# Two instructions in place of five for the factors of the last stage of a two-layer graph network, one core

## The chip, the cores and the metric

One core of one Trainium2 chip runs the whole program. The metric is device time in microseconds (us) of one execution, the median over several; lower is better.

## The reference, cut to what matters

50,000 nodes with 128 features, 50,000 edges sorted by target, two layers. The first layer (attention) leaves a node table x. The second, which the change touches, is this (the normalisation and ReLU in front of it give h):

```python
mask = sigmoid(relu(h[row] @ W1[:d] + h[col] @ W1[d:] + b1) @ W2 + b2)[:, 0]
seg_sum = segment_sum(mask, row, n)
w = mask / (seg_sum[row] + 1e-09)
agg = segment_sum(w[:, None] * h[col], row, n)
deg = segment_sum(ones_like(mask), row, n)
out_emb = where((deg > 0)[:, None], 0.5 * h + 0.5 * agg, h)
x = x + relu(out_emb @ Wl + bl)
```

So a node needs three sums over its edges: mask times h (128 values), mask (1 value) and the count of edges (1 value). Its output takes 0.5 / (sum of masks) as factor of the first, and 1 or 0.5 as factor of its own h.

## The kernel before, in words

Five engines run in parallel, each in its own program order, and meet at semaphores: TensorE (PE) multiplies, VectorE (DVE) and ScalarE (ACT) do elementwise work, GpSimd (POOL) issues indirect DMAs, SyncE (SP) issues plain DMAs. The program is a sequence of stages; three matter here.

**attention (from L917, about 567 to 1600 us).** First layer, in 28 chunks of 14 edges per partition. It also clears the table `sums` in HBM, which holds a row of 130 values per node: 128 for the messages, then the sum of masks (column D, D = 128) and the count (column D + 1). The source is a tile `zeros` of 14 times 130 values per partition, set once at L1034 by a memset whose end releases SP (`set_up`); SP then issues the first loads of the stage, and one clearing DMA per chunk (L1010).

**messages (from L1383, about 1650 to 2960 us).** Second layer, again 28 chunks. DVE builds `msg`, 130 values per edge: h times mask (L1600), the mask (L1599, a copy of 14 values per partition), and a constant 1 (L1547, set once). PE adds up edges with the same node inside a chunk (L1679), ACT copies the result out (L1633), and POOL adds the rows into `sums` by indirect DMAs that accumulate (L1464). Near its end SP fetches the first ten chunks of node rows for the next stage ahead (class `Ahead`).

**nodes_out (from L1689, about 2960 us to the end).** The update of the nodes, in 40 chunks: 39 of 128 partitions by 10 node rows, and a tail of 80 rows. There are ten buffers (`NB_OUT`) for each tile of a chunk. In program order, for chunk c:

- SP loads the chunk's rows of `sums` into `total` (L1715) and, from chunk 10 on, its node rows into `x1` (L1717). It issues these for chunk c + 8 in the turn in which it stores chunk c (L1720). Ahead of the loads it waits until the store that used the buffer has landed (that of chunk c - 2), ahead of the store until DVE has finished chunk c (`res_done`).
- DVE, `scales`: five small operations make the chunk's factors in `small`. Columns 128 and 129 of an `x1` row hold the scale and bias of the normalisation.
- ACT, `norm` (L1800): ten operations make relu(x * scale + bias), already times 1 or 0.5, into `mixed`; it waits for `biased`, which the last of the five raises, and raises `norm_done`.
- DVE, `mix` (L1733): ten operations add total * (0.5 / sum) to it.
- PE transposes `mixed` (`turn_over`, L1836), ACT copies it out of PSUM (`turn`, L1793), PE multiplies by Wl (`multiply`, L1827), DVE adds the bias bl (`finish`, L1742), and then takes the ReLU and adds x (`settle`, L1750).

The ten rows of a partition go through `mix` to `finish` in four groups of 3, 3, 3 and 1. The order of DVE's work is written out by hand (L1771 to L1783): a turn settles chunk `prev`, then for each group g mixes group g of chunk prev + 2, does part g of `scales` for chunk prev + 4, and finishes group g of chunk prev + 1. The five small operations lie in parts 0 to 2; between the parts DVE waits on its own semaphore `step`, twice per chunk (`STEPS = 2`):

```python
if part == 0:    # L1758, L1759
    s0 = (a[D] + 1e-9) * 2.0
    s1 = min(a[D + 1], 1.0) * -0.5
elif part == 1:  # L1762, L1763
    s3 = 1 / s0
    s2 = s1 + 1.0
elif part == 2:  # L1768
    s4, s5 = x[D:HW] * s2
```

ACT's turn for chunk c begins with the wait for `biased` of chunk c + 2; then it alternates `turn` of chunk c and `norm` of chunk c + 2, group by group.

Of the kernel before, what the change touches and what calls it, by code (L numbers as in the profile page):

```python
# [21 lines left out]
ALU = mybir.AluOpType  # L22
# [3 lines left out]
P = 128  # L26
N = 50000
E = 50000
D = 128
# [8 lines left out]
EC = 14  # L38
T = 2 * EC * -(-E // (P * 2 * EC))
# [22 lines left out]
HW = D + 2  # L62
PAIR = 2 * HW
AGG = D + 2
# [852 lines left out]
def attention(nc, m, k, e, first, by_src, by_dst, pairs, h_rev, sums, joint):  # L917
# [22 lines left out]
    part = m.sb("part", [P, D, SLOTS])  # L940
# [6 lines left out]
    stats = m.sb("at_stats", [P, EC, 6])  # L947
    small = m.sb("at_small", [P, 8, EC])
    turned = [m.sb(f"at_turned{i}", [P, TG, P]) for i in range(2)]
    zeros = m.sb("zeros", [P, EC * AGG])  # L950
    ps_t = m.ps("at_ps_t")
    ps_p = [m.ps(f"at_ps_p{i}") for i in range(2)]
    fades_ps = m.ps("at_fades", 4)
# [9 lines left out]
    zeroed, set_up = m.sem("at_zeroed"), m.sem("at_set_up")  # L963
    step, gaps, fade_done, weight_done, spread = (m.sem("at_step"), m.sem("at_gaps"), m.sem("at_fade"),
                                                  m.sem("at_weight"), m.sem("at_spread"))
# [5 lines left out]
    PUTS = 16 * EC  # L971
    STEPS = 14

    with nc.Block() as block:
# [24 lines left out]
        @block.sync  # L999
        def _(sp):  # L1000

            wait_apart(sp, k.sp_past, set_up, 1)

            def chunk(c, b, turn):
                wait_apart(sp, k.sp_past, ready, c + 1)
                sp.dma_start(dst_rows[b][:, :, :], by_dst[:, bass.ds(c * EC, EC), :]).then_inc(streamed[b], 16)
                if not (isinstance(c, int) and c == 0):
                    store_h(c - 1, 1 - b)
                wait_apart(sp, k.sp_past, picked[b], PICKS * (turn + 1))
                sp.dma_start(sums[bass.ds(c * (P * EC), P * EC), :].rearrange("(p j) f -> p (j f)", p=P),  # L1010
                             zeros[:, :]).then_inc(zeroed, 16)

            def store_h(c, b):
                wait_apart(sp, k.sp_past, norm_done, NT * (c + 1))
                sp.dma_start(h_rev[:, bass.ds((ECHUNKS - 1 - c) * EC, EC), :], h_rows[b][:, :, :]).then_inc(h_out[b], 16)

            edge_chunks(sp, chunk)
            store_h(ECHUNKS - 1, 1)
            sp.dma_start(sums[P * T:P * T + P, :], zeros[:, 0:AGG]).then_inc(zeroed, 16)
            wait_apart(sp, k.sp_past, zeroed, 16 * (ECHUNKS + 1))  # L1020
            for b in range(2):
                wait_apart(sp, k.sp_past, h_out[b], 16 * (ECHUNKS // 2))

        @block.vector
        def _(v):
# [5 lines left out]
            v.memset(joint["head"][:, :], 0.0)  # L1031
            for b in range(2):
                v.memset(out_rows[b][:, :, HW + D:PAIR], 0.0)
            v.memset(zeros[:, :], 0.0).then_inc(set_up, 1)  # L1034
            v.wait_ge(set_up, 1)

            def chunk(c, b, turn):
# [345 lines left out]
def messages(nc, m, k, e, ahead, pairs, h_rev, sums):  # L1383
# [12 lines left out]
    out = [m.sb(f"me_out{i}", [P, EC, AGG]) for i in range(2)]  # L1396
# [16 lines left out]
    msg = m.sb("me_msg", [P, EC, AGG])  # L1413
# [7 lines left out]
    mask = held[:, HF * SLOTS:HF * SLOTS + EC]  # L1421
# [11 lines left out]
    STEPS = 4 + NT  # L1433
# [19 lines left out]
    with nc.Block() as block:  # L1453
# [62 lines left out]
        def _(v):  # L1516
# [27 lines left out]
                v.memset(cross_cnt[b][:, :], 0.0)  # L1544
            for j in range(EC):
                v.tensor_scalar(spill[:, j:j + 1], k.trash[:, :], float(P * (j % 2)), None, op0=ALU.add)
            v.memset(msg[:, :, D + 1:AGG], 1.0).then_inc(set_up, 1)  # L1547
            v.wait_ge(set_up, 1)
            match(0, 0)

            def chunk(c, b, turn, after=True):
                base = c * STEPS

                def at(n):

                    v.wait_ge(step, base + n)


                wait_past(v, scanned, c)
                v.wait_ge(ends_in, c + 1)  # L1560
                v.tensor_copy(ends[:, :, 0:1], xn[1 - b][:, :, EC:SLOTS]).then_inc(step, 1)
                v.wait_ge(keep_in, c + 1)
                at(1)
                for fs in (slice(0, HF), slice(HF, D)):
                    ins = v.tensor_tensor_scan(xn[b][:, fs, :].rearrange("p f j -> p (f j)"), held[:, 0:HF * SLOTS],
                                               ends[:, fs, :].rearrange("p f j -> p (f j)"), 0.0, op0=ALU.mult, op1=ALU.add)
                ins.then_inc(scanned, 1)

                v.wait_ge(r_kept, NT * (c + 1))
                v.tensor_tensor(all_cnt[:, :], cnt[b][:, :], cross_cnt[b][:, :], op=ALU.add)  # L1570
                v.tensor_tensor(less[:, :], keys[b][:, :], spill[:, :], op=ALU.subtract).then_inc(step, 1)
                at(2)
                v.tensor_scalar(once[:, :], all_cnt[:, :], 1.0, None, op0=ALU.is_equal).then_inc(step, 1)
                at(3)
                v.tensor_tensor(to_f[:, :], once[:, :], less[:, :], op=ALU.mult).then_inc(step, 1)
                if after:
                    match(c + 1, 1 - b)
                at(4)
                if not (isinstance(c, int) and c < 2):
                    v.wait_ge(added, 16 * EC * (c - 1))  # L1580
                v.tensor_tensor(at_out[b][:, :], to_f[:, :], spill[:, :], op=ALU.add).then_inc(to_done, 1)  # L1581
                v.wait_ge(picked[b], 16 * EC * (turn + 1))
                z = prod[b]
                for g, (j, n) in enumerate(tgroups):
                    js = slice(j, j + n)
                    v.wait_ge(q_done, NT * c + g + 1)
                    v.tensor_tensor(z[:, js, 0:D], z[:, js, 0:D], ps_q[g % 2][:, 0:n * D].rearrange("p (j f) -> p j f", j=n),  # L1587
                                    op=ALU.add).then_inc(q_kept, 1)
                    v.wait_ge(q_kept, NT * c + g + 1)
                    v.scalar_tensor_tensor(out=z[:, js, 0:D], in0=z[:, js, 0:D], scalar=0.0,  # L1590
                                           in1=k.w2[:, :].unsqueeze(1).to_broadcast([P, n, D]), op0=ALU.max,
                                           op1=ALU.mult).then_inc(step, 1)
                at(4 + NT)
                v.tensor_reduce(logit[:, :], z[:, :, 0:D], AX.X, ALU.add).then_inc(dotted, 1)  # L1594
                v.wait_ge(dotted, c + 1)
                indices(c + 2, b)
                v.wait_ge(masked, c + 1)
                wait_past(v, v_done, NV * c)
                v.tensor_copy(msg[:, :, D:D + 1], mask.unsqueeze(2))  # L1599
                v.tensor_tensor(msg[:, :, 0:D], xn[b][:, :, 1:SLOTS].rearrange("p f j -> p j f"),  # L1600
                                mask.unsqueeze(2).to_broadcast([P, EC, D]), op=ALU.mult).then_inc(msg_done, 1)

# [86 lines left out]
def nodes_out(nc, m, k, ahead, pairs, sums, out):  # L1689
# [11 lines left out]
    biased, norm_done = m.sem("no_biased"), m.sem("no_norm_done")  # L1701
    step, mixed_done, turn_done, turn_kept, mul_done, y_done, res_done = (
        m.sem("no_step"), m.sem("no_mixed_done"), m.sem("no_turn_done"), m.sem("no_turn_kept"),
        m.sem("no_mul_done"), m.sem("no_y_done"), m.sem("no_res_done"))
    STEPS = 2

    with nc.Block() as block:
        @block.sync
        def _(sp):
# [17 lines left out]
        def _(v):  # L1727
# [25 lines left out]
            def scales(ch, part):  # L1753

                p, n, s, a, x = ch.parts, ch.tiles, small[ch.buf], total[ch.buf], x1[ch.buf]
                if part == 0:
                    v.wait_ge(sum_in[ch.buf], 16 * (ch.turn + 1))
                    v.tensor_scalar(s[0:p, 0, 0:n], a[0:p, 0:n, D], 1e-9, 2.0, op0=ALU.add, op1=ALU.mult)  # L1758
                    v.tensor_scalar(s[0:p, 1, 0:n], a[0:p, 0:n, D + 1], 1.0, -0.5, op0=ALU.min, op1=ALU.mult).then_inc(step, 1)  # L1759
                elif part == 1:  # L1760
                    v.wait_ge(step, STEPS * ch.c + 1)  # L1761
                    v.reciprocal(s[0:p, 3, 0:n], s[0:p, 0, 0:n])  # L1762
                    v.tensor_scalar(s[0:p, 2, 0:n], s[0:p, 1, 0:n], 1.0, None, op0=ALU.add).then_inc(step, 1)  # L1763
                elif part == 2:
                    v.wait_ge(step, STEPS * ch.c + 2)  # L1765
                    v.wait_ge(x_in[ch.buf], 16 * (ch.turn + Ahead.PIECES))
                    wait_past(v, norm_done, ch.c - (NB_OUT - 1))
                    v.tensor_tensor(s[0:p, 4:6, 0:n], x[0:p, 0:n, D:HW].rearrange("p j two -> p two j"),  # L1768
                                    s[0:p, 2, 0:n].unsqueeze(1).to_broadcast([p, 2, n]), op=ALU.mult).then_inc(biased, 1)

            def body(prev, now, next_, soon, coming):  # L1771

                if prev:
                    settle(prev)
                if next_:
                    v.wait_ge(norm_done, next_.c + 1)
                for g in range(NGROUPS):
                    if next_ and g < next_.groups():
                        mix(next_, g)
                    if coming:  # L1780
                        scales(coming, g)
                    if now and g < now.groups():
                        finish(now, g)  # L1783
# [135 lines left out]
```

## Time and profile before

| | us |
|---|---|
| median of 3 runs | 3219.78 |
| lowest and highest of them | 3216.21, 3222.34 |
| the profiled execution: its time | 3220.1 |
| the profiled execution: its span in the trace | 3218.3 |

The profile is one execution. Its page gives the busy time of each engine and the span in 40 slices, a digit per slice for the busy tenths. The trace behind it lists single instructions with start and duration; on DVE and ACT an instruction can begin before the one ahead of it has ended, so durations overlap, and the distance from one start to the next is what an instruction takes of the engine's time. A note in square brackets is idle time of the engine just before the instruction, with the work that ended it.

### The profile page before, as it was taken

What the parts mean: (1) busy time and instruction counts of PE and PEld (TensorE: products, weight loads), DVE (VectorE), ACT (ScalarE), POOL (GpSimd) and SP (SyncE); (2) the same over time, 40 slices, a digit from 0 to 9 for tenths busy, and PEclk for the clock granted to TensorE, in tenths of its full rate; (3) what the DMA queues carried; (4) which work ended last, traced back from release to release, by engine and by line L of the source; (5) the groups of instructions that cost most, each with busy time, mean ns of one, the idle gap of its engine ahead of it and who ended that gap; (6) DMA issues with size and microseconds to landing.
All of it is one profiled execution on the core that took longest, in us unless ns stands there. A gap on an engine that the chain in (4) does not pass through costs nothing. (4 is left out here: it accounts for less than half of the span.)

```text
span 3218.3 us, 36026 instructions
## 1 busy us (share of the span) xinstructions
PE 1293.9 (40%) x8254; PEld 1177.8 (37%) x8254; DVE 1988.2 (62%) x5921; ACT 1193.5 (37%) x2707; POOL 2193.8 (68%) x1973
## 2 busy tenths in 40 slices
PE   5778876121122111222125334433343333430776
PEld 5778776111112111121125233332333233320555
DVE  7667765677776777767656444544454444530999
ACT  5677775333333333333212122111211122111887
POOL 6577777577777777777647888888888888874000
PEclk9888886555555655555556566656666566655999
DMA  7889885344334443344323333333334444433996
GB/s 224 301 308 315 316 310 193 120 143 137 127 127 139 137 142 126 127 137 132 104 68 55 61 63 61 63 60 62 62 61 72 78 82 78 82 37 92 283 325 203
DMA packets 332452, 451.59 MB, mean 140 GB/s; under 512 B 43206, under 2 KB 272128, under 8 KB 327390
## 3 DMA queue, kind: packets, MB, share of 16 engines
q1 hardware_dynamic: 216542, 312.63, 28.4%
q0 software_dynamic: 113088, 137.57, 21.8%
q10 hardware_dynamic: 2752, 0.60, 0.1%
q8 instruction: 27, 0.44, 0.1%
q14 instruction: 43, 0.35, 0.0%
HBM read 209.19 MB, written 261.01 MB: 146 GB/s over the span
## 5 line engine op out<-in xcount | busy, mean ns | idle before, releaser
L1464 POOL DMA_INDIRECT sums<-me_out,me_to x392 | 634.2, 1618 | 152.6 <-issue 114.9
L984 POOL DMA_INDIRECT node_pairs<-at_out,put_at x392 | 413.4, 1055 | 153.6 <-issue 118.5
L622 POOL DMA_INDIRECT dst_rows<-in_x_dram,in_dst_at x392 | 375.1, 957 | 163.7 <-issue 113.4
L1457 POOL DMA_INDIRECT me_prod<-node_pairs,me_at x392 | 389.5, 994 | 128.0 <-issue 118.9
L266 POOL DMA_INDIRECT at_src<-by_src,src_at x392 | 375.6, 958 | 127.4 <-issue 119.8
L1176 PE MATMUL at_ps_t<-ident,at_h 128*128 128x128 f32 x392 | 101.4, 402 | 821.1 <-ACT at_h L1157 728.7
L1176 PEld LDWEIGHTS at_ps_t<-ident,at_h 128*128 128x128 f32 x392 | 71.5, 211 | 837.1 <-ACT at_h L1157 836.7
L1668 PE MATMUL me_ps_q<-w_dst,me_turned 128*128 128x128 f32 x784 | 142.1, 345 | 381.6 <-DVE me_prod L1587 381.6
L1529 DVE SCALAR_TENSOR_TENSOR me_same<-me_ps_r,me_keys,upto 128x128 f32<-128x128 f32 x392 | 115.2, 347 | 269.7 <-PE me_ps_r L1646 269.6
L1668 PEld LDWEIGHTS me_ps_q<-w_dst,me_turned 128*128 128x128 f32 x784 | 130.7, 255 | 391.8 <-issue 388.4
L1679 PE MATMUL me_ps_v<-me_msg,me_same 128*128 128x130 f32 x784 | 172.3, 351 | 201.4 <-DVE me_msg L1600 201.4
L1679 PEld LDWEIGHTS me_ps_v<-me_msg,me_same 128*128 128x128 f32 x784 | 149.0, 261 | 209.5 <-issue 179.9
L1581 DVE TENSOR_TENSOR me_to<-me_to_f,me_spill 128x14 int32<-128x14 f32 x28 | 4.9, 173 | 346.9 <-DMA sums<-me_out,me_to 346.9
L1800 ACT ACTIVATE no_mixed<-no_x,no_small 128x128 f32<-128x128 f32 x391 | 165.8, 486 | 70.6 <-DVE no_small L1768 70.6
L886 PE MATMUL ps_a<-proj,turned 128*128 128x132 f32 (+1 forms) x782 | 173.7, 308 | 10.2 <-DVE pair_rows L756 8.0
L1621 ACT ACTIVATE me_turned<-me_ps_t 128x512 f32<-128x512 f32 x112 | 60.9, 544 | 310.5 <-PE me_ps_t L1657 310.2
L1627 ACT ACTIVATE me_held<-me_logit,b 128x14 f32<-128x14 f32 x28 | 7.7, 276 | 441.0 <-DVE me_logit L1594 441.0
L1130 DVE TENSOR_TENSOR at_out<-at_ps_p,b 128x512 f32<-128x512 f32 x112 | 67.4, 622 | 162.5 <-PE at_ps_p L1186 162.5
L887 PE MATMUL ps_b<-w_src,turned 128*128 128x128 f32 (+1 forms) x782 | 167.1, 299 | 0.0
L823 ACT ACTIVATE src_rows<-pair_rows,small 128x128 f32<-128x128 f32 x391 | 166.4, 488 | 0.5 <-DVE small L743 0.5
L1157 ACT ACTIVATE at_h<-at_out,at_small 128x128 f32<-128x128 f32 x392 | 153.8, 479 | 27.1 <-DVE at_small L1108 27.1
L1150 ACT ACTIVATE at_small<-at_small,eps 128x14 f32<-128x14 f32 x28 | 8.6, 306 | 399.0 <-DVE at_small L1099 399.0
(259 smaller groups left out, 4653.5 us busy)
## 6 DMA issues: line engine op xcount, KB each, us to landing
node_pairs<-pair_rows SPq DMA_DIRECT2D x39, 1300.0 KB
at_dst<-by_dst SPq DMA_DIRECT2D x28, 924.0 KB, 6.6
by_src<-src_rows SPq DMA_DIRECT2D x39, 660.0 KB
by_dst<-dst_rows SPq DMA_DIRECT2D x39, 660.0 KB
sums<-zeros SPq DMA_DIRECT2D x28, 910.0 KB, 4.3
no_total<-sums SPq DMA_DIRECT2D x39, 650.0 KB, 7.1
h_rev<-at_h SPq DMA_DIRECT2D x28, 896.0 KB, 3.9
me_h<-h_rev SPq DMA_DIRECT2D x196, 128.0 KB, 2.1
```

What stands on the lines that cost most here:

```text
L266: pool.indirect_dma_start(self.rows[b][:, j, :], None, by_src[:, :], bass.IndirectOffsetOnAxis(self.at[b][:, j:j + 1], 0)).then_inc(self.p ...
L622: pool.indirect_dma_start(dst_rows[coming.buf][:, j, 0:D], None, x[:, :], bass.IndirectOffsetOnAxis(dst_at[coming.buf][:, j:j + 1], 0)).th ...
L823: ins = act.activation(src_rows[node.buf][0:p, j, 0:D], pair_rows[node.buf][0:p, j, 0:D], ACT.Relu, bias=s[0:p, 7, j:j + 1], scale=s[0:p, ...
L886: pe.matmul(ps_a[b][0:p, i * XT:(i + 1) * XT], turned[b][:, i, 0:p], k.proj[:, 0:XT], start=True, stop=True)
L887: ins = pe.matmul(ps_b[b][0:p, i * D:(i + 1) * D], turned[b][:, i, 0:p], k.w1_src[:, :], start=True, stop=True)
L984: pool.indirect_dma_start(pairs[:, :], bass.IndirectOffsetOnAxis(put_at[b][:, j:j + 1], 0), out_rows[b][:, j, :], None, bounds_check=N - 1 ...
L1176: ins = pe.transpose(ps_t[:, i * P:(i + 1) * P], h_rows[b][:, EC - 1 - (j + i), :], k.ident[:, :])
L1457: pool.indirect_dma_start(prod[b][:, j, :], None, halves[:, :], bass.IndirectOffsetOnAxis(at_in[b][:, j:j + 1], 0)).then_inc(picked[b], 16)
L1464: pool.indirect_dma_start(sums[:, :], bass.IndirectOffsetOnAxis(at_out[b][:, i:i + 1], 0), out[b][:, i, :], None, compute_op=ALU.add).then ...
L1668: ins = pe.matmul(ps_q[g % 2][:, i * D:(i + 1) * D], turned[g % 2][:, i, :], k.w1_dst[:, :], start=True, stop=True)
L1679: ins = pe.matmul(into, same[b][:, j + i, :], msg[:, j + i, :], start=True, stop=not two)
L1800: ins = act.activation(mixed[ch.buf][0:p, j, :], x1[ch.buf][0:p, j, 0:D], ACT.Relu, bias=s[0:p, 5, j:j + 1], scale=s[0:p, 4, j:j + 1])
```

## The change

Rows of `sums` no longer begin at zero but at 0 (128 times), 2e-9 and 1. Each edge adds 2 * mask and -0.5 in the last two columns instead of mask and 1. Column D of a node's row is then 2 * (sum + 1e-9), and column D + 1 is 1 - 0.5 * count; its maximum with 0.5 is 1 without edges and 0.5 with any. The factors therefore need one reciprocal and one operation that takes the maximum and multiplies. Both stand in part 0; parts 1 and 2 are gone. The waits for the node rows (`x_in`) and for the buffer (`norm_done` of chunk c - 9) move from part 2 to part 0, the two waits on `step` inside `scales` go, and a wait on `step` (the reciprocal of the chunk to be mixed) is added in front of `mix`. The tile `zeros` becomes `blank`, set by three memsets.

```diff
     turned = [m.sb(f"at_turned{i}", [P, TG, P]) for i in range(2)]
-    zeros = m.sb("zeros", [P, EC * AGG])
+    blank = m.sb("blank", [P, EC, AGG])
     ps_t = m.ps("at_ps_t")
...
                 sp.dma_start(sums[bass.ds(c * (P * EC), P * EC), :].rearrange("(p j) f -> p (j f)", p=P),
-                             zeros[:, :]).then_inc(zeroed, 16)
+                             blank[:, :, :].rearrange("p j f -> p (j f)")).then_inc(zeroed, 16)
 
...
             store_h(ECHUNKS - 1, 1)
-            sp.dma_start(sums[P * T:P * T + P, :], zeros[:, 0:AGG]).then_inc(zeroed, 16)
+            sp.dma_start(sums[P * T:P * T + P, :], blank[:, 0, :]).then_inc(zeroed, 16)
             wait_apart(sp, k.sp_past, zeroed, 16 * (ECHUNKS + 1))
...
                 v.memset(out_rows[b][:, :, HW + D:PAIR], 0.0)
-            v.memset(zeros[:, :], 0.0).then_inc(set_up, 1)
+            v.memset(blank[:, :, 0:D], 0.0)
+            v.memset(blank[:, :, D:D + 1], 2e-9)
+            v.memset(blank[:, :, D + 1:AGG], 1.0).then_inc(set_up, 1)
             v.wait_ge(set_up, 1)
...
                 v.tensor_scalar(spill[:, j:j + 1], k.trash[:, :], float(P * (j % 2)), None, op0=ALU.add)
-            v.memset(msg[:, :, D + 1:AGG], 1.0).then_inc(set_up, 1)
+            v.memset(msg[:, :, D + 1:AGG], -0.5).then_inc(set_up, 1)
             v.wait_ge(set_up, 1)
...
                 wait_past(v, v_done, NV * c)
-                v.tensor_copy(msg[:, :, D:D + 1], mask.unsqueeze(2))
+                v.tensor_scalar(msg[:, :, D], mask, 2.0, None, op0=ALU.mult)
                 v.tensor_tensor(msg[:, :, 0:D], xn[b][:, :, 1:SLOTS].rearrange("p f j -> p j f"),
...
         m.sem("no_mul_done"), m.sem("no_y_done"), m.sem("no_res_done"))
-    STEPS = 2
-
     with nc.Block() as block:
...
                     v.wait_ge(sum_in[ch.buf], 16 * (ch.turn + 1))
-                    v.tensor_scalar(s[0:p, 0, 0:n], a[0:p, 0:n, D], 1e-9, 2.0, op0=ALU.add, op1=ALU.mult)
-                    v.tensor_scalar(s[0:p, 1, 0:n], a[0:p, 0:n, D + 1], 1.0, -0.5, op0=ALU.min, op1=ALU.mult).then_inc(step, 1)
-                elif part == 1:
-                    v.wait_ge(step, STEPS * ch.c + 1)
-                    v.reciprocal(s[0:p, 3, 0:n], s[0:p, 0, 0:n])
-                    v.tensor_scalar(s[0:p, 2, 0:n], s[0:p, 1, 0:n], 1.0, None, op0=ALU.add).then_inc(step, 1)
-                elif part == 2:
-                    v.wait_ge(step, STEPS * ch.c + 2)
                     v.wait_ge(x_in[ch.buf], 16 * (ch.turn + Ahead.PIECES))
                     wait_past(v, norm_done, ch.c - (NB_OUT - 1))
-                    v.tensor_tensor(s[0:p, 4:6, 0:n], x[0:p, 0:n, D:HW].rearrange("p j two -> p two j"),
-                                    s[0:p, 2, 0:n].unsqueeze(1).to_broadcast([p, 2, n]), op=ALU.mult).then_inc(biased, 1)
+                    v.scalar_tensor_tensor(out=s[0:p, 4:6, 0:n], in0=a[0:p, 0:n, D + 1].unsqueeze(1).to_broadcast([p, 2, n]),
+                                           scalar=0.5, in1=x[0:p, 0:n, D:HW].rearrange("p j two -> p two j"),
+                                           op0=ALU.max, op1=ALU.mult).then_inc(biased, 1)
+                    v.reciprocal(s[0:p, 3, 0:n], a[0:p, 0:n, D]).then_inc(step, 1)
 
...
                     v.wait_ge(norm_done, next_.c + 1)
+                    v.wait_ge(step, next_.c + 1)
                 for g in range(NGROUPS):
```

## Rows read from the trace of the kernel before

**Rows 1.** the page: the span, and DVE's busy tenths in 40 slices

```profile
span 3218.3 us, 36026 instructions
DVE  7667765677776777767656444544454444530999
```

**Rows 2.** windows, one turn: us, busy PE, PEld, DVE, ACT, POOL, PEclk, DMA share, GB/s

```profile
3068.91:3075.05 6.14, 4.33 (x32) 3.44 (x31) 6.11 (x22) 5.24 (x16) 0.00 (x0) 1.00 1.07 329
```

**Rows 3.** who waited for whom, 2960 to 3218 us: us in total, times, longest

```profile
DVE no_mixed L1733 <- ACT no_mixed L1800: 3.2, 2, 2.4
DVE no_total L1742 <- PE no_ps_y L1827: 2.1, 3, 1.0
```

**Rows 4.** timeline of DVE, one turn with its five small operations: start us, us

```profile
3067.22 1.49 DVE L1750 SCALAR_TENSOR_TENSOR no_x<-no_total,no_x 128x1280 f32<-128x1280 f32 x1
3068.63 0.87 DVE L1733 SCALAR_TENSOR_TENSOR no_mixed<-no_total,no_small,no_mixed 128x128 f32<-128x128 f32 x3
3069.42 0.16 DVE L1758 TENSOR_SCALAR no_small<-no_total 128x10 f32<-128x10 f32 x1
3069.50 0.16 DVE L1759 TENSOR_SCALAR no_small<-no_total 128x10 f32<-128x10 f32 x1
3069.58 0.55 DVE L1742 TENSOR_TENSOR no_total<-no_ps_y,bl 128x384 f32<-128x384 f32 x1
...
3070.83 0.20 DVE L1762 RECIPROCAL no_small<-no_small 128x10 f32<-128x10 f32 x1
3070.96 0.10 DVE L1763 TENSOR_SCALAR no_small<-no_small 128x10 f32<-128x10 f32 x1
3070.98 0.55 DVE L1742 TENSOR_TENSOR no_total<-no_ps_y,bl 128x384 f32<-128x384 f32 x1
...
3072.23 0.17 DVE L1768 TENSOR_TENSOR no_small<-no_x,no_small 128x20 f32<-128x20 f32 x1
3072.33 0.54 DVE L1742 TENSOR_TENSOR no_total<-no_ps_y,bl 128x384 f32<-128x384 f32 x1
...
3073.36 1.50 DVE L1750 SCALAR_TENSOR_TENSOR no_x<-no_total,no_x 128x1280 f32<-128x1280 f32 x1
```

**Rows 5.** timeline of DVE, the first turn without them, near the end

```profile
3202.22 1.49 DVE L1750 SCALAR_TENSOR_TENSOR no_x<-no_total,no_x 128x1280 f32<-128x1280 f32 x1
...
3207.96 1.49 DVE L1750 SCALAR_TENSOR_TENSOR no_x<-no_total,no_x 128x1280 f32<-128x1280 f32 x1
```

**Rows 6.** timeline of DVE and ACT, the start of the stage

```profile
2966.26 0.17 DVE L1758 TENSOR_SCALAR no_small<-no_total 128x10 f32<-128x10 f32 x1 [78.13 <-DMA no_total<-sums]
...
2966.82 0.19 DVE L1768 TENSOR_TENSOR no_small<-no_x,no_small 128x20 f32<-128x20 f32 x1
...
2967.04 7.80 ACT L1800 ACTIVATE no_mixed<-no_x,no_small 128x128 f32<-128x128 f32 x20 [70.61 <-DVE no_small L1768]
```

**Rows 7.** timeline of PE and ACT, the same turn as rows 4

```profile
3070.27 0.91 PE L1827 MATMUL no_ps_y<-wl,no_turned 128*128 128x128 f32 x6 [0.63 <-DVE no_total L1742]
...
3072.67 0.49 ACT L1793 ACTIVATE no_turned<-no_ps_t 128x384 f32<-128x384 f32 x1 [0.90 <-PE no_ps_t L1836]
```

**Rows 8.** windows (loads alone), SP's waits, and DMA issues with us to landing

```profile
2966.00:2970.00 4.00, 0.00 (x0) 0.00 (x0) 1.37 (x10) 2.96 (x8) 0.00 (x0) 0.50 1.01 415
...
SPq L80 <- DVE no_x L1750: 44.4, 20, 2.5
...
no_total<-sums SPq DMA_DIRECT2D x39, 650.0 KB, 7.1
out_dram<-no_x SPq DMA_DIRECT2D x39, 640.0 KB, 5.4
no_x<-node_pairs SPq DMA_DIRECT2D x29, 650.0 KB, 7.2
```

**Rows 9.** two lines outside the stage: the memset of zeros, the mask's copy

```profile
L1034 DVE MEMSET zeros<- x1: 1575/1575/1575, 568.2 to 568.2; 128x1820 f32 x1
...
L1599 DVE COPY me_msg<-me_held x28: 182/183/185, 1692.2 to 2884.9; 128x14 f32<-128x14 f32 x28
```

## The prediction

> **What bounds the kernel now.** I read the page first: of a span of 3218.3 us the last stage takes the last tenth or so, and only there does DVE show busy tenths of 9 [rows 1]. In the two stages ahead, where the change touches the clearing tile and the mask's column, DVE stands at 4 to 7: not the engine that those stages wait for. Then the windows, cut to one turn of the last stage: of 6.14 us DVE is busy 6.11, ACT 5.24, PE 4.33, and the DMA share is 1.07 at 329 GB/s [rows 2]. Two resources look full, so the waits decide which one leads: in the whole stage DVE waits only 3.2 us for ACT and 2.1 us for PE (both in the first turns) and, after the first two chunks, never for a load [rows 3]; SP, which issues the transfers, waits for DVE instead, 44.4 us in 20 turns, some 2.2 us in each [rows 8]. So DVE sets the pace, and a turn is the sum of DVE's starts. Last the timeline of one turn, read from start to start: the five small operations overlap their neighbours, so their durations are not what they cost [rows 4].
>
> **The steady turns.** From L1758 to the L1742 behind it are 0.16 us, from L1762 to its L1742 0.15, from L1768 to its L1742 0.10: together 0.41 us [rows 4]. A check: the first turn without them, near the end, has 5.74 us from one settle to the next, against 6.14 with them, 0.40 less [rows 4, 5].
>
> The two new operations have no row of their own. The maximum-and-multiply works on 20 elements, as L1768 does; that one takes 0.10 us of DVE [rows 4]. It could be as little as the 0.08 of a 10-element operation (L1758 to L1759) and as much as the whole 0.17 that L1768 lasts, if something held the next. The second strided input is the only difference; L1758 reads `total` at the same stride for 0.08. I take 0.10. The reciprocal takes 0.13 from its start to that of L1763; the pair with L1763 takes 0.15, so it lies between 0.07 (0.15 less 0.08) and its whole 0.20 [rows 4]. I take 0.13, since the input's place is all that changes. So the new pair costs 0.23 (0.15 to 0.37), and a turn saves 0.41 - 0.23 = 0.18; with the 0.40 of the check 0.17, which I take (0.03 to 0.26).
>
> How many turns: 40 chunks have factors, four of them are done before the first settle, the other 36 in turns in which DVE leads. 36 x 0.17 = 6.1 us (1 to 9.4).
>
> **The start.** DVE begins L1758 at 2966.26, when the first sums have landed; L1768, the fifth operation, begins at 2966.82 and lasts 0.19; ACT starts at 2967.04 and then runs 20 operations without a gap, 7.80 us [rows 6]. With the change `biased` rises after the first operation, at about 2966.45: ACT starts 0.56 us earlier, and as DVE waits for ACT there [rows 3], the stage starts 0.56 earlier. The factors of chunks 1 to 3 lie beside ACT's run and PE's first groups: nothing (cover gone: 0.17 each).
>
> **The waits.** Those for the node rows and the buffer now stand two groups earlier, and behind them queue the rest of the turn: `finish`, which PE waits for, and `settle`, which SP's store waits for. In the steady turns both are long satisfied. A chunk's loads are issued in the turn that begins with the settle of the chunk nine before it, hence within 6.1 us of it, and land 7.1 and 7.2 us after issue [rows 8]; DVE asks for them five turns after that settle, some 30.7 us. That leaves 17 us or more. The new wait on `step` ahead of `mix` is for a reciprocal two turns old: nothing. ACT gains from the earlier `biased`: its turn begins with a wait of 0.90 us, whose end at 3072.67 follows L1768 (3072.23 plus 0.17) [rows 4, 7]; that wait shrinks, but nobody on the path waits for ACT.
>
> **Outside the stage.** SP's first load of the attention stage waits for the memset, so its time counts. 1820 elements took 1.575 us [rows 9]; 1792 in rows of 128 should take 1.55, and the two short ones some 0.04 each behind it: +0.05 us (0 to +0.2). The clearing DMAs move the same bytes in the same number. In the messages stage a 14-element copy of 0.183 us from PSUM becomes a 14-element multiply from the same place [rows 9]; 28 times a few hundredths at the very most, in a stage where DVE has idle time: 0 (-0.5 to +0.5). The constant -0.5 costs what 1 did.
>
> **Sum.** -6.1 - 0.56 + 0.05 = -6.6 us. The profiled execution took 3220.1 us, 0.3 above the median of 3219.8, so I set the sum against the median: 3213.2. A change under about 0.2% (6.4 us) can hardly be told from none in this kernel, whose three runs lie 6 us apart; my sum is 0.21%, right at that edge.
>
> **Rivals.**
>
> *Each operation costs its whole duration.* If each of the five held DVE to its end, the terms would be durations: removed 0.16 + 0.16 + 0.20 + 0.10 + 0.17 = 0.79, added 0.17 + 0.20 = 0.37, saved 0.42 a turn; 36 x 0.42 + 0.5 = 15.6, to 3204. Against it: L1759 starts 0.08 after L1758, which lasts 0.16, and the turn without the five is only 0.40 shorter [rows 4, 5]. The Trainium skill, "VectorE: DVE Perf Modes", section "The DRAIN you can't avoid", states such a rule: the next operation starts only when the pipe has run empty. The starts in this trace do not follow it.
>
> *The transfers take over.* A DMA share of 1.07 is above the 1.01 of the stretch in which nine loads run alone at 415 GB/s [rows 2, 8], so the engines have hardly a gap. A chunk moves 1940 KB; at 5.97 us a turn that is 333 GB/s, which no turn here has to sustain yet. If DVE could not get ahead of transfers that need 6.14, the 29 turns with all three [rows 8] would gain nothing: 7 x 0.17 + 0.5 = 1.7, to 3218. Against it: the 17 us of slack, while 29 x 0.17 is 5 us of lag. DVE can outrun the queue to the end. The Trainium skill, "DMA: Bandwidth & Descriptors", section "Specifications", gives about 358 GB/s as HBM limit of a core, by which the queue could even follow (estimate 5.5 us a chunk); the share says there is less room.
>
> *The freed time turns into waits for PE or ACT*, and the change does not do what it says: only the start remains, 3219.3. Against it: PE's group that was let go by `finish` ends at 3071.18, and DVE comes to it at 3072.33; 1.15 us to spare, of which 0.25 go [rows 4, 7].
>
> *Slower: a convoy at the new wait.* Pressed by a faster DVE, the queue might lose rate. Once the lag passes 17 us, from about 0.6 us a chunk (6.55 us, 303 GB/s), DVE stands in part 0 with `finish` and `settle` behind it, so stores and the loads behind them are later still. At 7.1 us a chunk: 29 x 1.13 - 17 - 6.6 is about +9, to 3229. For it: the share above 1; against it: landing times of 7 us leave far more than a turn.
>
> **How the numbers follow.** Forecast 0.82, of which 0.47 falls beyond the 0.2% and 0.35 within, as the sum is on the edge; whole durations 0.03 (faster); transfers 0.06 and PE or ACT 0.05 (both within); convoy 0.04 (slower). So faster 0.50, same 0.46, slower 0.04. The range: the steady turns' upper bound and the start give about -9.8, 3210, and the runs scatter by 2 or 3 us: 3208 at the low end. The lower bound gives -1.5, 3218.3; the transfers and the PE rival lie at 3218 and 3219.3: 3219.5 at the high end. Whole durations, the convoy and stray runs stay outside.
>
> **What would show it.** In the profile after: turns of 5.97 us, DVE still at 9 tenths and without waits; from the new operation's start to the reciprocal's 0.10, from there to `finish` 0.13; ACT's first operation 0.2 us after DVE's first, not 0.8; landing times longer by a few us towards the end of the loads, with SP now waiting less for DVE. Wrong would be: turns of 6.14 with DVE idle for DMA or PE, a pair that takes 0.37 or more, or a different time in the messages stage, which the change should leave alone.

## The result, and the profile after

| | kernel before | changed kernel |
|---|---|---|
| median, us | 3218.90 (7 runs) | 3206.53 (7 runs) |
| lowest to highest | 3216.21 to 3222.95 | 3204.15 to 3211.81 |
| profiled execution, us | 3220.1 | 3206.57 |

The ratio is 0.9961, 95% interval 0.9949 to 0.9972: some 12 us faster, where 6.6 had been forecast. The median lies below the low end of the range (3208). The page after, against [rows 1]:

```profile
span 3204.8 us, 35926 instructions
DVE  7676774677776777777646445444454445430999
```

DVE is at 9 tenths only in the last slices, as before. One turn in windows, against [rows 2] (us, busy PE, PEld, DVE, ACT, POOL, clock, DMA share, GB/s):

```profile
3054.70:3060.63 5.93, 4.03 (x30) 3.40 (x30) 5.90 (x18) 5.25 (x15) 0.00 (x0) 1.00 1.06 331
```

The turn is 5.93 us, 0.21 shorter (0.215 in the mean of the stage's middle); DVE fills it but for 0.03, ACT and PE keep their room, the transfers run at 331 GB/s. The timeline of one turn of DVE, against [rows 4]:

```profile
3052.51 1.49 DVE L1750 SCALAR_TENSOR_TENSOR no_x<-no_total,no_x 128x1280 f32<-128x1280 f32 x1
3053.92 0.87 DVE L1733 SCALAR_TENSOR_TENSOR no_mixed<-no_total,no_small,no_mixed 128x128 f32<-128x128 f32 x3
3054.70 0.18 DVE L1760 SCALAR_TENSOR_TENSOR no_small<-no_total,no_x 128x20 f32<-128x20 f32 x1
3054.81 0.21 DVE L1763 RECIPROCAL no_small<-no_total 128x10 f32<-128x10 f32 x1
3054.93 0.50 DVE L1742 TENSOR_TENSOR no_total<-no_ps_y,bl 128x384 f32<-128x384 f32 x1
3055.35 0.87 DVE L1733 SCALAR_TENSOR_TENSOR no_mixed<-no_total,no_small,no_mixed 128x128 f32<-128x128 f32 x3
3056.14 0.55 DVE L1742 TENSOR_TENSOR no_total<-no_ps_y,bl 128x384 f32<-128x384 f32 x1
3056.61 0.87 DVE L1733 SCALAR_TENSOR_TENSOR no_mixed<-no_total,no_small,no_mixed 128x128 f32<-128x128 f32 x3
...
3058.43 1.49 DVE L1750 SCALAR_TENSOR_TENSOR no_x<-no_total,no_x 128x1280 f32<-128x1280 f32 x1
```

The two operations begin at 3054.70 and 3054.81 and `finish` at 3054.93, as forecast: 0.11 and 0.12. But the `finish` behind the reciprocal is followed by `mix` after 0.42 us (3054.93 to 3055.35), the next one after 0.47 (3056.14 to 3056.61). DVE's waits in the stage, against [rows 3], stay as small as they were:

```profile
DVE no_mixed L1733 <- ACT no_mixed L1795: 3.3, 2, 2.3
DVE no_total L1742 <- PE no_ps_y L1822: 2.3, 4, 1.0
```

The start, against [rows 6], DVE and then ACT:

```profile
2960.87 0.20 DVE L1760 SCALAR_TENSOR_TENSOR no_small<-no_total,no_x 128x20 f32<-128x20 f32 x1 [78.50 <-DMA no_total<-sums]
2960.98 0.21 DVE L1763 RECIPROCAL no_small<-no_total 128x10 f32<-128x10 f32 x1
```

```profile
2961.10 7.80 ACT L1795 ACTIVATE no_mixed<-no_x,no_small 128x128 f32<-128x128 f32 x20 [71.69 <-DVE no_small L1760]
```

ACT starts 0.23 us after DVE, not 0.78. SP's waits and the landing times (last number, us), against [rows 8]:

```profile
SPq L80 <- DVE no_x L1750: 36.7, 20, 2.2
```

```profile
no_total<-sums SPq DMA_DIRECT2D x39, 650.0 KB, 6.9
out_dram<-no_x SPq DMA_DIRECT2D x39, 640.0 KB, 5.7
no_x<-node_pairs SPq DMA_DIRECT2D x29, 650.0 KB, 6.9
```

SP waits less for DVE, and transfers land as before: the rate rose without a queue.

From the first factor operation to the end of the last settle the stage took 247.8 us before (2966.26 to 3214.07) and takes 239.7 now (2960.87 to 3200.58): 8.1 us. The other 5.4 us of the two profiled executions lie ahead: the stage begins that much earlier. Between GpSimd's first and last issue of each, its first stage (before 542 us) has 2.5 of these, attention 1.0, messages 1.7. The first stage is untouched by the change and takes 521 to 533 us over all eighteen profiles, so its part can be scatter of single executions; the ratios below, from several executions each, have to say how much of the rest is real. A gain ahead of the stage was not forecast.

### The profile page after: what moved, and what is told of

It is laid out like the page before. It is cut to its first block and busy times, and to the rows that moved or that the text cites. A ratio compares the mean times of both kernels' runs of the same rounds, so it can differ in the third digit from the quotient of the medians.

```text
span 3204.8 us, 35926 instructions
## 1 busy us (share of the span) xinstructions
PE 1291.1 (40%) x8254; PEld 1184.2 (37%) x8254; DVE 1980.7 (62%) x5803; ACT 1193.9 (37%) x2707; POOL 2189.4 (68%) x1973
```

## The experiments

Sixteen kernels, each beside the kernel before on the same chip. "Stage" is the last stage as just measured, "turn" the mean distance of settles in its middle, "messages" the time from GpSimd's first to last issue of the messages stage; these three are from the one profiled execution of each run, the ratios from several. Five chips were used (e1 to e4, e5 to e7, e8 to e11, e12 to e14, e15 and e16); a ratio compares on one chip, the profile columns also across them. The expectations weigh three theories: A, the whole gain is DVE's time in the last stage and the rest scatter; B, the new format of the sums shortens the stages ahead; C, a program that lies differently shortens them.

| run | ratio (95% interval) | turn | stage | messages |
|---|---|---|---|---|
| kernel before | | 6.14 | 247.8 | 1299.8 |
| changed kernel | 0.9961 (0.9949 to 0.9972) | 5.93 | 239.7 | 1298.1 |
| e1 before again | 0.9998 (0.9989 to 1.0007) | 6.14 | 248.2 | 1300.8 |
| e2 producers | 0.9997 (0.9988 to 1.0006) | 6.14 | 248.0 | 1298.4 |
| e3 two operations | 0.9975 (0.9964 to 0.9985) | 5.93 | 240.1 | 1300.9 |
| e4 swapped | 0.9964 (0.9950 to 0.9978) | 5.93 | 239.6 | 1299.4 |
| e5 changed again | 0.9964 (0.9951 to 0.9978) | 5.93 | 239.4 | 1297.3 |
| e6 factors on GpSimd | 0.9935 (0.9921 to 0.9948) | 5.83 | 236.8 | 1294.1 |
| e7 half settle | one run, 3184.45 us | 5.26 | 213.6 | 1299.4 |
| e8 idle GpSimd work | 1.0003 (0.9994 to 1.0012) | 6.14 | 247.7 | 1300.6 |
| e9 message columns | 1.0003 (0.9993 to 1.0013) | 6.14 | 247.8 | 1300.1 |
| e10 padded | 0.9971 (0.9961 to 0.9981) | 5.93 | 239.8 | 1299.0 |
| e11 two operations again | 0.9975 (0.9966 to 0.9984) | 5.93 | 239.5 | 1300.0 |
| e12 clearing tile | 0.9992 (0.9982 to 1.0002) | 6.14 | 248.2 | 1297.4 |
| e13 producers again | 0.9989 (0.9980 to 0.9997) | 6.14 | 247.8 | 1295.5 |
| e14 factors on GpSimd again | 0.9929 (0.9917 to 0.9942) | 5.83 | 236.6 | 1295.4 |
| e15 three memsets of 0 | 0.9999 (0.9990 to 1.0008) | 6.14 | 247.8 | 1298.9 |
| e16 memset of 1 | 0.9994 (0.9985 to 1.0003) | 6.14 | 247.6 | 1301.3 |

**e1, the kernel before again.** No edit.

> The kernel before, once more, against itself: ratio 1.000, and how far its interval reaches is the floor for all that follows (from the seven runs so far about 0.1% either way). If the profiled start of the last stage (2966.3 us in the first profile, 2960.9 in that of the changed kernel) moves by several us here too, the 5.3 us that the changed kernel gained ahead of that stage can be scatter. Both theories: the last stage itself takes 247.8 us from DVE's first factor operation to its last, turns of 6.14.

0.9998. The floor is 0.1%, and the profiled start of the last stage is within a us of the first profile's.

**e2 and e13, the sums' new format with the five operations.**

```diff
 (clearing tile and message columns as in the change)
-s[0:p, 0, 0:n], a[0:p, 0:n, D], 1e-9, 2.0, op0=ALU.add, op1=ALU.mult
+s[0:p, 0, 0:n], a[0:p, 0:n, D], 0.0, 1.0, op0=ALU.add, op1=ALU.mult
-s[0:p, 1, 0:n], a[0:p, 0:n, D + 1], 1.0, -0.5, op0=ALU.min, op1=ALU.mult
+s[0:p, 1, 0:n], a[0:p, 0:n, D + 1], 0.5, -1.0, op0=ALU.max, op1=ALU.add
```

> Only the sums' new format (start values 2e-9 and 1, twice the mask and -0.5 gathered), with the five operations kept in the same places (their constants changed so that they give the same factors). Theory A (all of the gain is DVE's time in the last stage, the rest is scatter between executions): no change, 1.000 within 0.1%, turns of 6.14. Theory B (the new format shortens the stages ahead of the last one): about -4.3 us, 0.9987.

> The sums' new format with the five operations, once more. Theory B: messages stage near 1298.5 us again (1298.4 in the first profile), accumulating issue 1616 ns, total about -2 us. Theory A: one profile was chance; 1300.4 us, 1620 ns, 0 us.

0.9997, then 0.9989. The first alone looked like nothing, the second is 3.5 us. Both profiles have a shorter messages stage: 1298.4 and 1295.5 us, where e1 has 1300.8.

**e3 and e11, the two operations alone.**

```diff
 (nodes_out as in the change, attention and messages as before, but)
-v.memset(zeros[:, :], 0.0)
+v.memset(zeros[:, :], 2e-9)
```

> Only the two operations in place of five; the clearing tile is set by one memset (2e-9 everywhere), the mask is copied and 1 is gathered, as before, so the factors lack the doubling and the half: another output than the reference's, the same work in time. Theory A: the whole stage gain, -8.1 us, 0.9975, turns of 5.925. Theory B: the same -8.1, so that with the producers' -4.3 the changed kernel's -12.4 is made up. Theory C (a program of another length lies differently and that alone moves the earlier stages): -12, 0.9961.

> The two operations alone once more (factors without the doubling and the half, so another output). Theory A: 0.9975 again (8.1 us). Theory C: each program has its own offset ahead of the last stage; this one's was under 1 us and stays so, with GpSimd's first stage again near 521 us where the kernel before has 527 to 529.

0.9975 twice, about 8 us: the stage's gain and no more. Theory A holds for this half of the change, Theory C's offset of -12 does not. GpSimd's first stage, 521 us in e3, was 527 in e11: scatter.

**e4, the order of the two swapped.**

```diff
-(scalar_tensor_tensor ...)
 v.reciprocal(s[0:p, 3, 0:n], a[0:p, 0:n, D]).then_inc(step, 1)
+(scalar_tensor_tensor ...)
```

> The changed kernel with the reciprocal ahead of the maximum-and-multiply, so that the small operation and not the 384-element finish follows the reciprocal. If the reciprocal really takes 0.13 us and the finish behind it is shorter for some other reason (0.42 in place of 0.47), the turn grows to about 5.97. If what follows a reciprocal always starts about 0.055 late in the records and gives that back, then the multiply behind it takes 0.04 or 0.05, the finish 0.47 again, and the turn stays at 5.925.

The turn stays at 5.93. The timeline of its pair:

```profile
3054.18 0.87 DVE L1733 SCALAR_TENSOR_TENSOR no_mixed<-no_total,no_small,no_mixed 128x128 f32<-128x128 f32 x3
3054.97 0.20 DVE L1760 RECIPROCAL no_small<-no_total 128x10 f32<-128x10 f32 x1
3055.09 0.13 DVE L1761 SCALAR_TENSOR_TENSOR no_small<-no_total,no_x 128x20 f32<-128x20 f32 x1
3055.15 0.55 DVE L1742 TENSOR_TENSOR no_total<-no_ps_y,bl 128x384 f32<-128x384 f32 x1
3055.61 0.86 DVE L1733 SCALAR_TENSOR_TENSOR no_mixed<-no_total,no_small,no_mixed 128x128 f32<-128x128 f32 x3
```

Now the multiply follows the reciprocal, and it takes 0.06 from its start to `finish` where it took 0.11 in the other place, while `finish` has its 0.46 back. From the first start to `finish` are 0.18 us here; in the changed kernel 0.23, less the 0.05 that `finish` gives back. So in both orders what follows the reciprocal begins about 0.05 late and takes as much less, and the reciprocal takes 0.07 or 0.08 of DVE's time, not the 0.13 from its start to the next.

**e5, the changed kernel again.** No edit.

> The changed kernel once more, for a second sample of its ratio beside the 24 runs of the kernel before. Theory A (the last stage's 8.1 us are all there is): 0.9975, within 0.1%. Theory C (some 4 us more lie ahead of the last stage): 0.9961 again. In either case turns of 5.925 and 239.7 us from the first factor operation to the end.

0.9964, beside theory C's 0.9961. Its interval still holds theory A's 0.9975; that of the result, which ends at 0.9972, does not.

**e6 and e14, the maximum and multiply on GpSimd.**

```diff
-v.scalar_tensor_tensor(out=s[0:p, 4:6, 0:n], ..., op0=ALU.max, op1=ALU.mult).then_inc(biased, 1)
+pool.tensor_scalar(s[0:p, 2, 0:n], a[0:p, 0:n, D + 1], 0.5, None, op0=ALU.max).then_inc(halved, 1)
+...
+pool.tensor_tensor(s[0:p, 4:6, 0:n], x..., s[0:p, 2, 0:n]..., op=ALU.mult).then_inc(biased, 1)
```

> The changed kernel with the maximum-and-multiply taken off DVE and put on GpSimd, which has nothing else to do in the last stage, as two operations (maximum, then multiply); the reciprocal stays on DVE. If DVE's starts still add up to the turn: 5.925 less 0.105 is 5.82, 36 turns save 3.8 us more, 0.9962 by theory A (-12 us in all). If the transfers take over between 333 and 341 GB/s, turns stay near 5.9 and DVE shows waits for loads. If GpSimd's operations are slow (over 1 us), only the start suffers, by what they take beyond 0.2 us.

> The factors' maximum and multiply on GpSimd, once more, for a second sample of 0.9935 and of where it comes from: last stage near 236.8 us and turns of 5.83 (2.9 us less than the changed kernel), the other 6 us ahead of it, where GpSimd's issues take 948 ns for the node rows (954 otherwise) and 1602 ns for the sums (1616 to 1621 otherwise). If that was chance, its issues are back at 954 and 1616 and the ratio near 0.9955.

0.9935 and 0.9929, better than either kernel: some 21 to 23 us under the kernel before. One turn of DVE, and GpSimd at the start of the stage:

```profile
3043.78 1.49 DVE L1751 SCALAR_TENSOR_TENSOR no_x<-no_total,no_x 128x1280 f32<-128x1280 f32 x1
3045.18 0.87 DVE L1734 SCALAR_TENSOR_TENSOR no_mixed<-no_total,no_small,no_mixed 128x128 f32<-128x128 f32 x3
3045.97 0.21 DVE L1759 RECIPROCAL no_small<-no_total 128x10 f32<-128x10 f32 x1
3046.10 0.51 DVE L1743 TENSOR_TENSOR no_total<-no_ps_y,bl 128x384 f32<-128x384 f32 x1
3046.52 0.87 DVE L1734 SCALAR_TENSOR_TENSOR no_mixed<-no_total,no_small,no_mixed 128x128 f32<-128x128 f32 x3
...
3049.60 1.49 DVE L1751 SCALAR_TENSOR_TENSOR no_x<-no_total,no_x 128x1280 f32<-128x1280 f32 x1
```

```profile
2952.88 0.26 POOL L1782 TENSOR_SCALAR no_small<-no_total 128x10 f32<-128x10 f32 x1 [13.39 <-DMA no_total<-sums]
2953.30 0.24 POOL L1786 TENSOR_TENSOR no_small<-no_x,no_small 128x20 f32<-128x20 f32 x1 [0.15 <-POOL no_small L1782]
```

Settles are 5.82 apart (3043.78, 3049.60): the 0.10 of the operation that left. That is 2.9 us of the stage. The other 6 us or so lie ahead of it, in stages whose code is the same, and GpSimd's accumulating issues are shorter there, 1602 ns in the mean, where the kernel before has 1618 (count; after the bar busy us and mean ns of one; then idle time):

```profile
L1466 POOL DMA_INDIRECT sums<-me_out,me_to x392 | 627.9, 1602 | 153.1 <-issue 114.9 <-DMA sums<-me_out,me_to 27.3 <-ACT me_out L1635 8.3
```

**e8, idle work for GpSimd in the kernel before.**

```diff
+pool.memset(idle[:, 0, :], 0.0)   # per chunk, each behind a wait
+pool.memset(idle[:, 1, :], 0.0)
```

> The kernel before with two small memsets per chunk on GpSimd in the last stage, on a scratch tile that nothing reads: no work is taken away and none is added to an engine that leads. Theory C (what GpSimd's own program contains later on shifts its indirect DMA issues in the earlier stages): its issues get shorter as in the run with the factors on GpSimd (948 in place of 958 ns for the node rows, 1602 in place of 1618 for the sums) and the time falls by 4 to 7 us, 0.998. Theory A and B: 1.000 within 0.1%. Last stage 247.8 us in any case.

```profile
L1464 POOL DMA_INDIRECT sums<-me_out,me_to x392 | 635.2, 1620 | 154.5 <-issue 114.8 <-DMA sums<-me_out,me_to 28.9 <-ACT me_out L1633 8.2
```

Nothing moves: work on GpSimd in the last stage does not by itself shorten its earlier issues. What in e6 does is open; its two kinds of operations are what e8 lacks.

**e7, half of the settle left out of the changed kernel.**

```diff
-x = x1[ch.buf][0:ch.parts, 0:ch.tiles, 0:D]
+x = x1[ch.buf][0:ch.parts, 0:ch.tiles, 0:D // 2]
```

> The changed kernel with the last ReLU and addition of a chunk done for 64 of the 128 columns only (the other half of the output stays without it), which takes about 0.67 us off DVE's turn: to 5.26, where the transfers would need 378 GB/s and ACT's 5.24 us of work fill the turn. If the transfers keep up, 36 turns give 24 us and landing times stay near 7 us. If they top out near 340 GB/s, landing times rise chunk by chunk, and after about 17 us of lag DVE waits for loads; ACT as the bound would show as DVE waiting for PE or ACT with landing times unchanged.

A window, DVE's waits, SP's waits and landing times in the loads' last third:

```profile
3105.00:3125.00 20.00, 15.35 (x115) 13.07 (x116) 19.86 (x66) 19.93 (x54) 0.00 (x0) 1.00 1.12 359
```

```profile
DVE no_mixed L1733 <- ACT no_mixed L1795: 3.3, 2, 2.3
DVE no_total L1742 <- PE no_ps_y L1822: 2.0, 3, 1.0
```

```profile
SPq L80 <- DMA out_dram<-no_x: 19.1, 20, 1.2
SPq L1715 <- DMA out_dram<-no_x: 6.5, 7, 1.1
```

```profile
out_dram<-no_x SPq DMA_DIRECT2D x8, 640.0 KB, 7.7
no_total<-sums SPq DMA_DIRECT2D x7, 650.0 KB, 6.8
no_x<-node_pairs SPq DMA_DIRECT2D x7, 650.0 KB, 6.8
```

Turns of 5.26 all the same. The share goes to 1.12 and 359 GB/s, a store needs 7.7 us to land (5.7 in the changed kernel), and SP now waits for stores, near 1 us a turn. After the first two chunks DVE still never waits for a load: the lag stays inside the slack. ACT, busy 19.93 of 20 us, fills the turn beside DVE.

**e9, the message columns alone.**

```diff
-v.tensor_copy(msg[:, :, D:D + 1], mask.unsqueeze(2))
+v.tensor_scalar(msg[:, :, D], mask, 2.0, None, op0=ALU.mult)
 (-0.5 for 1.0, and the five operations' constants to match)
```

> The kernel before with the message's two last columns as in the changed kernel (twice the mask by a multiply, -0.5), while sums are cleared with zeros by one memset and the five operations stay, their constants changed so that the factors are the same. Theory B in its narrow form (the gathered values or the multiply shorten the messages stage, which took 1298.1 us and less in three profiles of changed kernels and 1299.8 to 1300.9 in three with the old format): messages stage 1298, total -2 us. Theory A: 1300, no change.

No change in time, in the messages stage or in the issues (1621 ns, as in e1): the multiply costs what the copy did.

**e10, the changed kernel with waits in the room of the removed operations.**

```diff
+elif part in (1, 2):
+    v.wait_ge(sum_in[ch.buf], 16 * (ch.turn + 1))
+    v.sem_inc(spare, 1)
```

> The changed kernel with a satisfied wait and a semaphore increment on DVE in each of parts 1 and 2, which gives DVE's program about its old length without work. Theory A and B: turns of 5.93, time as the changed kernel, 0.9963. Theory C in the form that the length of DVE's program moves the earlier stages: the 3.6 us ahead of the last stage go, 0.9975.

0.9971, between the two expectations; its interval holds both. The turn is 5.93: the satisfied waits cost DVE nothing that shows in it.

**e12, the clearing tile alone.**

```diff
-v.memset(zeros[:, :], 0.0)
+v.memset(blank[:, :, 0:D], 0.0)
+v.memset(blank[:, :, D:D + 1], 1e-9)
+v.memset(blank[:, :, D + 1:AGG], 1.0)
 (the five operations' constants to match)
```

> The kernel before with the clearing tile alone changed: three memsets, start values 0, 1e-9 and 1, with the constants of the five operations changed so that the factors are the same; message columns as before. Theory B in the form left by the run with the message columns alone: the tile's part of the change shortens the messages stage, so its length is near 1298.5 us in place of 1300.4 and GpSimd's accumulating issue near 1616 ns in place of 1620; total -2 us. If neither part alone does it, 1300 us and 1620 ns, no change in total.

0.9992, with 1.0 inside the interval. GpSimd's accumulating issues in e1, e12 and e13:

```profile
L1464 POOL DMA_INDIRECT sums<-me_out,me_to x392 | 635.4, 1621 | 154.2 <-issue 114.9 <-DMA sums<-me_out,me_to 28.6 <-ACT me_out L1633 8.1
```

```profile
L1466 POOL DMA_INDIRECT sums<-me_out,me_to x392 | 632.0, 1612 | 154.3 <-issue 114.6 <-DMA sums<-me_out,me_to 28.7 <-ACT me_out L1635 8.3
```

```profile
L1466 POOL DMA_INDIRECT sums<-me_out,me_to x392 | 631.3, 1610 | 153.3 <-issue 115.0 <-DMA sums<-me_out,me_to 27.5 <-ACT me_out L1635 8.3
```

1621 ns in e1 (1618 in the first profile of the kernel before), 1612 and 1610 here, 392 times: 2.4 to 4.3 us of busy time in a stage in which GpSimd's issues set the pace (with the 0.3 us between two of them they fill 1257 of its 1300 us). On one chip the gap is smaller: 1621 in e1 and e3, 1617 and 1614 in e2 and e4. Across the profiles, those with the new tile have 1610 to 1618 (e6 and e14, with their other edit, 1602 and 1604), those without it (e15 and e16 below too) 1618 to 1621: a shift that shows in the mean, with ends that touch.

**e15 and e16, the memsets without the values, values without the memsets.**

```diff
-v.memset(zeros[:, :], 0.0)
+v.memset(wide[:, :, 0:D], 0.0)          # e15
+v.memset(wide[:, :, D:D + 1], 0.0)      # e15
+v.memset(wide[:, :, D + 1:AGG], 0.0)    # e15
+v.memset(zeros[:, :], 1.0)              # e16, in place of these
```

> The kernel before with the clearing tile set by three memsets, all of them to 0: the new instructions without the new values, same output as before. If the instructions (two more on DVE ahead of the messages stage, a program that lies differently) are what shortens GpSimd's accumulating issues, they take 1610 to 1616 ns again, the messages stage 1295 to 1299 us, and the time falls by about 3 us. If the values do it: 1620 ns, 1300.4 us, 1.000.

> The kernel before with one memset of the clearing tile to 1 in place of 0: every sum begins at 1, so the output differs from the reference's; the instructions are as before. If the start values shorten the accumulation, the messages stage takes 1295 to 1299 us and the accumulating issue 1610 to 1616 ns; if the instructions do, 1300.4 us and 1620 ns, 1.000.

```profile
L1467 POOL DMA_INDIRECT sums<-me_out,me_to x392 | 634.1, 1618 | 153.5 <-issue 114.7 <-DMA sums<-me_out,me_to 28.2 <-ACT me_out L1636 8.1
```

```profile
L1464 POOL DMA_INDIRECT sums<-me_out,me_to x392 | 635.3, 1621 | 153.9 <-issue 114.6 <-DMA sums<-me_out,me_to 28.3 <-ACT me_out L1633 8.4
```

In time neither shows a gain: 0.9999 and 0.9994, 1618 and 1621 ns. The single issues tell the two apart. Here is the start of the same chunk in e1 and in e13, DVE and then GpSimd:

```profile
2288.63 0.17 DVE L1581 TENSOR_TENSOR me_to<-me_to_f,me_spill 128x14 int32<-128x14 f32 x1 [12.82 <-DMA sums<-me_out,me_to]
2288.83 0.69 DVE L1587 TENSOR_TENSOR me_prod<-me_prod,me_ps_q 128x512 f32<-128x512 f32 x1
2289.55 0.69 DVE L1590 SCALAR_TENSOR_TENSOR me_prod<-me_prod,w 128x512 f32<-128x512 f32 x1
2289.70 2.04 POOL L1464 DMA_INDIRECT sums<-me_out,me_to  x1 [0.30 <-issue]
```

```profile
2289.09 0.17 DVE L1583 TENSOR_TENSOR me_to<-me_to_f,me_spill 128x14 int32<-128x14 f32 x1 [13.02 <-DMA sums<-me_out,me_to]
2289.41 0.69 DVE L1589 TENSOR_TENSOR me_prod<-me_prod,me_ps_q 128x512 f32<-128x512 f32 x1
2290.13 0.69 DVE L1592 SCALAR_TENSOR_TENSOR me_prod<-me_prod,w 128x512 f32<-128x512 f32 x1
2290.10 1.62 POOL L1466 DMA_INDIRECT sums<-me_out,me_to  x1 [0.30 <-issue]
```

A chunk has 14 accumulating issues. All but the first take the same in every kernel except e6 and e14 (581.1 to 581.6 us in sum). The first is long where DVE's multiplication by `w`, a part of the mask (L1590, in e13 L1592), began 0.045 us or more ahead of it: 373 issues of 1.78 to 2.14 us, each ending 2.17 to 2.20 us after that multiplication began. Where it began later the issue took 1.54 to 1.63 us: 95 issues. In the 26 chunks in which the two stand close there is no exception in any of the eighteen profiles.

In every second chunk from the third to the 25th DVE's addition (L1587, in e13 L1589) begins after `me_to`, the target rows, by 0.20 us in all seven kernels with one memset, and by 0.32 us or more in all eleven with three, whatever the values. That moves the multiplication to about the start of the issue: 24 or 25 of 28 first issues are long with one memset, 14 to 20 with three, 20 of them in e15. So the two added instructions go with the shorter stage, and the values do not. Sorted by memsets, the messages stages no longer touch: 1295.5 to 1299.4 us with three (without e6 and e14), mean 1298.2, and 1299.8 to 1301.3 with one, mean 1300.5. The same order holds on each chip that ran both kinds. The time of e15 does not confirm a gain of 2.3 us, but its interval does not exclude it.

## Why the prediction was wrong

**What bounds the kernel: right.** DVE's starts add up to the turn before and after, and e7 and e6 show the same when more is taken off.

**The five operations removed: right**, 0.41 us a turn by their starts. **The maximum-and-multiply: right**, 0.10 forecast, 0.11 measured. **The reciprocal: the term that was mis-sized.** The prediction took 0.13, its distance to the next start, "since the input's place is all that changes". It had the better number in the same rows: the pair with L1763 takes 0.15, less 0.08 is 0.07, and named it only as the lower bound. e4 shows that 0.07 to 0.08 is the price. The pair costs 0.18, not 0.23, a turn saves 0.215, not 0.17, and 36 turns give 7.7 us, not 6.1: 1.6 us.

**The start: right**, 0.55 us (0.78 to 0.23) against 0.56. With the turns that makes 8.2; from end to end the stage measures 8.1 us, where 6.7 were forecast, and e3 and e11 show it in time as 0.9975.

**Outside the stage: the step that failed.** It said +0.05 for the memsets and 0 (-0.5 to +0.5) for the messages, in a stage where DVE has idle time. The memsets cost what was said (1.62 us in place of 1.575), the message columns nothing (e9). But the messages stage is 2.3 us shorter in the mean of the nine kernels with three memsets than in that of the seven with one, and 2.0 of these lie in the first issues of the chunks. DVE is not the engine that this stage waits for; yet where its multiplication begins goes with how long the first issue of GpSimd takes, and two more instructions shifted that. A different time in the messages stage is what the prediction itself had named as a sign of being wrong. In time, two operations (0.9975) and producers (0.9993 in the mean of the two) make 0.9968; the changed kernel has 0.9961 and 0.9964, and the intervals hold the rest. Open is why two more instructions make DVE begin later, and what in the order of the two starts holds the issue.

**The miss in sum**, 6.7 us: 1.4 in the last stage, 2.3 in messages, 0.9 because the median of the kernel before, 3219.8 of three runs, is 3218.9 of seven. The other 2 lie within the interval, which is 3.7 us to either side.

**The waits: right, but for the landing times.** Nothing queues at the new place, landing times do not grow. The forecast that they would by a few us towards the end was wrong: the transfers had room for 331 GB/s.

**The rivals.** Whole durations: the total came closer to it than the forecast did, yet it is wrong by its own mechanism; the starts lie 0.11 and 0.12 apart for operations of 0.18 and 0.21, and the turn fell by 0.21, not 0.42. The Trainium skill's rule on the pipe that must run empty ("VectorE: DVE Perf Modes", "The DRAIN you can't avoid") is not borne out for these operations; the same section lets a next operation that is not held start earlier. Transfers: not here, and in e7 they show as SP's waits, not DVE's. PE or ACT: not here. The convoy: not even at 5.26 us a turn.

**The chances.** The edge case of 0.2% was drawn too finely. The range's low end was built from the run scatter and one term's bound, and had nothing for a gain in a stage the change hardly touches.

## What to carry to other kernels

Price a small operation by what the whole group around it takes, start to start over two or three neighbours, not by the distance to the next start alone: an operation like the reciprocal shifts its neighbour's record. When the stage's own gain and the total disagree, split the change by stage and time the halves, and let a profile of each unchanged stage say where the rest lies, by single instructions too: a mean of 392 issues hid that one in fourteen had changed. An engine that nothing waits for can still change how long another's instruction takes, by when it begins. An idle engine is the next place for small work: moving the remaining multiply to GpSimd made a kernel of 0.993, faster than both, though only 2.9 us of that are the move's own.

## What the runs showed that was not expected

GpSimd's indirect issues take different times in different programs, in two ways. The first accumulating issue of a chunk takes 1.6 us or about 2, by whether a DVE operation began ahead of it; two more memsets over a thousand us earlier changed how often. And with tensor operations on GpSimd in a later stage (e6, e14) nearly all accumulating issues are shorter, 1572 ns against 1586 or 1587 in the median, and so are those for the rows of `by_src`, 944 against 952 to 955; the cause of that is open. At 392 issues a stage, 10 ns are 4 us, more than many an edit is worth. And the mix of loads and stores that showed a DMA share of 1.07 could still go from 329 to 359 GB/s (e7): a share above 1 is not yet the end of a queue's rate.
